# Tests moved into an idle wait, a branch moved ahead of the last step, a bias product split in two, and two tile sums moved to TensorE

**Trace summary.** One profiled execution on the slowest core, in us unless ns is written; L12 is line 12 of the kernel. 1 busy time (PEld: TensorE's weight loads), 2 busy tenths in 40 slices (PEclk: granted clock), 3 DMA queues, 4 the chain that ended last, 5 costly groups with the idle time before them and its releaser, 6 DMA issues.

```text
span 179.0 us, 2232 instructions; the slowest of 8 cores (171.2 to 179.0 us)
## 1 busy us (share of the span) xinstructions
PE 154.9 (87%) x749; PEld 113.1 (63%) x749; DVE 109.3 (61%) x277; ACT 78.7 (44%) x180; POOL 41.4 (23%) x59
## 2 busy tenths in 40 slices
PE   7999998999998639999969997779998999489940
PEld 5567866997775325767747332448886887358840
DVE  0099686776485666681178564382663878983184
ACT  2128775963133306521386775422454777012200
POOL 0042000222232449000001767302000254500000
PEclk9999999555599999955999999999999999999995
DMA  6999910000000007100000000000000000000001
GB/s 133 222 352 342 328 57 0 5 0 0 0 2 0 4 5 290 65 0 2 0 0 0 4 0 0 2 0 4 0 0 0 5 0 0 0 2 4 0 0 59
DMA packets 2880, 8.44 MB, mean 47 GB/s; under 512 B 352, under 2 KB 736, under 8 KB 2864
## 3 DMA queue, kind: packets, MB, share of 16 engines
q1 hardware_dynamic: 2576, 7.81, 13.7%
q10 hardware_dynamic: 288, 0.43, 1.1%
HBM read 7.97 MB, written 0.26 MB: 46 GB/s over the span
## 4 chain that ended last, share of the span: by engine, by line
PE 69%; DVE 16%; ACT 5%; issue 5%; POOL 2%; DVEq 0%; ACTq 0%; POOLq 0%
PE PS L412 11%; PE PS L781 5%; PE PS L543 5%; PE PS L470 5%; PE PS L466 4%; PE PS L527 4%; PE PS L708 3%; PE PS L606 3%; PE PS L697 3%; PE PS L592 2%; PE PS L698 2%; PE PS L785 2%; PE PS L524 2%; PE PS L660 2%; PE PS L788 2%
## 5 line engine op out<-in xcount | busy, mean ns | idle before, releaser
L466 PE MATMUL PS<-ADJH,ONR 128*128 128x512 f32 x70 | 23.0, 461 | 3.8 <-DVE arena L1410 1.6
L466 PEld LDWEIGHTS PS<-ADJH,ONR 128*128 128x128 f32 x70 | 13.7, 211 | 9.6 <-DVE arena L1410 2.0
L1051 POOL TENSOR_TENSOR arena<-arena,CC 128x512 f32<-128x512 f32 x8 | 8.4, 1046 | 32.5 <-DVE arena L1205 24.1
L1015 ACT ACTIVATE arena<-PS,WT 128x64 f32<-128x64 f32 x56 | 12.2, 329 | 5.2 <-PE PS L788 5.2
L1348 DVE TENSOR_REDUCE NMX<-PS 128x1 f32<-128x1024 f32 x8 | 9.7, 1224 | 5.5 <-PE PS L698 5.5
L527 PE MATMUL PS<-TG,OH 128*128 128x128 f32 x72 | 12.4, 304 | 0.0
L543 PE MATMUL PS<-XWHL,ADJH 128*128 128x130 f32 x63 | 11.8, 347 | 0.6 <-ACT ADJH L854 0.4
L527 PEld LDWEIGHTS PS<-TG,OH 128*128 128x128 f32 x72 | 12.2, 238 | 0.0
L606 PE MATMUL PS<-arena,CN 128*128 128x512 f32 x16 | 10.5, 741 | 1.7 <-POOL arena L1051 1.7
L543 PEld LDWEIGHTS PS<-XWHL,ADJH 128*128 128x128 f32 x63 | 10.5, 250 | 2.0 <-issue 1.0
L974 ACT ACTIVATE arena<-PS,NMX 128x1024 f32<-128x1024 f32 x8 | 8.9, 1116 | 6.2 <-DVE NMX L1348 6.2
(11 more groups left out here) (259 smaller groups left out, 336.7 us busy)
## 6 DMA issues: line engine op xcount, KB each, us to landing
RAW<-in_adj_tr SPq DMA_DIRECT2D x8, 512.0 KB, 12.4
arena<-in_l_weights SPq DMA_DIRECT2D x1, 1536.0 KB, 7.8
arena<-in_h_tr SPq DMA_DIRECT2D x2, 256.0 KB, 8.1
WT<-in_weights SPq DMA_DIRECT2D x1, 386.0 KB, 9.5
CN<-in_consts ACTq DMA_DIRECT2D x1, 257.0 KB, 6.6
arena<-in_x_tr SPq DMA_DIRECT2D x1, 256.0 KB, 4.7
HNAT<-in_h_nat SPq DMA_DIRECT2D x1, 256.0 KB, 8.0
XN<-in_x_nat SPq DMA_DIRECT2D x1, 256.0 KB, 16.3
```

The costliest lines, as they stand in the source:

```text
L466: pe.matmul(PS[:, bank, :], ONR[:, :], ADJH[:, 0, 0:HALF], start=True, stop=True)
L1015: ins = act.activation(PR[t][:, HALF + d * F:HALF + (d + 1) * F], PS[:, YPAIR[t % len(YPAIR)][1], d * F:(d + 1) * F], ACT.Copy, scale=wt(W ...
```

**Timings so far.**

| what | value |
| --- | --- |
| time, median of 3 (lowest to highest) | 182.44 us (180.96 to 184.51) |
| the profiled execution's own time; span of its slowest core, core 4 | 180.8 us; 179.0 us |
| spans of the eight cores | 176.0, 176.0, 172.6, 172.8, 179.0, 173.1, 171.2, 172.6 us |
| busy share of the span, core 4: PE, PEld, DVE, ACT, POOL | 87%, 63%, 61%, 44%, 23% |
| core 7, 31 to 40 us: DVE busy | 8.48 of 9 us |
| core 7, L1216, the remainder of the last adjacency tile | 1.69 us |
| core 7, DVE idle ahead of L1179 (end of the wait for the slot rows) | 2.04 us |
| core 4, L1313, the two subtractions | 0.69 and 1.40 us |
| granted clock 31 to 40 us: core 4; core 6 | 0.51; 1.00 |
| core 4, L338, first remainder of the first norm | starts 79.46, 0.29 us |
| core 4, L466, first filler behind the products of the third layer | starts 150.95 us |

**Reference program.**

```python
x = layernorm(x + L0(x, H, adj, ...)); x = layernorm(x + L1(x, adj, ...))
x = layernorm(x + L2(x, adj, embedding, weight, bias)); x = layernorm(x + L3(x, adj, ...))

# L0, hyperedges and industry
h = x @ W;  agg = einsum('ben,bnf->bef', alpha, h)
all_he = beta[..., None] * h[:, None] + (1.0 - beta[..., None]) * agg[:, :, None]
industry = einsum('nm,bmf->bnf', adj / deg, x @ W_ind)
g = einsum('bne,benf->bnf', coefs1, elu(all_he))
pair = stack([industry, g], axis=2)
coefs2 = softmax(tanh(pair @ fcW + fcb) @ av, axis=-1)
out = einsum('bnk,bnkf->bnf', coefs2, pair)
# L1: attention over nodes, then adj;  L3: twice relu(A z W)
# L2
w = einsum('nd,dkio->nkio', embedding, weight);  b = einsum('nd,do->no', embedding, bias)
x_g = [x, A x, 2 A A x - x];  out = einsum('bnki,nkio->bno', x_g, w) + b
```

**Patch.** Tests and remainder: the count of each node's hyperedges, its test and the remainder (now in halves) leave the slot loop and stand in VectorE's wait for the slot rows; ScalarE's first sum of low bits moves up, and two filling matmuls stand behind TensorE's slot rows. The flags are summed one slot earlier, and so is the last adjacency product. VectorE reads the flag and branches ahead of the last bending, not behind it. GpSimd's two operations that halve and add are dropped, and VectorE's two pairs become two operations. Half of the bias product moves behind the attention; the fillers around it change. In the third layer TensorE adds up tiles 5 and 7 by 17 matmuls with the identity each; VectorE folds tile 6 alone, GpSimd tiles 0 to 4.

```diff
@@ TensorE
-                    pe.wait_ge(adj_low, 1)
+                    pe.wait_ge(adj_low, 2)
...
                 ins.then_inc(sm_sum, 1)
+                keep_clock(2, 2)
...
-                between = {0: lambda: industry([6]), 1: lambda: industry([7]), 6: flags, 7: industry_low}
+                between = {0: lambda: industry([6]), 1: lambda: industry([7]), 5: flags, 6: industry_low}
...
-                keep_clock(3, 2)
+                keep_clock(6, 2)
...
-                    if h == 0:
-                        keep_clock(1, 6)
-                ins.then_inc(sc2_ready, 1)
-
+                        if t == NT - 1:
+                            ins.then_inc(sc2_ready, 1)
+                        elif t < NT - 2:
+                            keep_clock(1, 6)
+
+                def bias_part(q, bank):
+                    for t in (2 * q, 2 * q + 1):
+                        ins = pe.matmul(PS[:, bank, t * F:(t + 1) * F], EMBT[:, tile(t)], BIAS[:, :], start=True, stop=True)
+                    ins.then_inc(bo_ready, 1)
+
+                keep_clock(4, 4)
                 pe.wait_ge(emb_in, 32)
-                for q in range(PIECES):
-                    for t in (2 * q, 2 * q + 1):
-                        ins = pe.matmul(PS[:, 6, t * F:(t + 1) * F], EMBT[:, tile(t)], BIAS[:, :], start=True, stop=True)
-                    if q == PIECES - 1:
-                        ins.then_inc(bo_ready, 1)
-                    keep_clock(3, 4)
+                bias_part(0, 6)
+                keep_clock(3, 4)
+                bias_part(1, 6)
+                keep_clock(3, 4)
                 pe.wait_ge(ln_var, L_0 + 1)
-                keep_clock(3, 4)
+                keep_clock(4, 4)
...
-                keep_clock(8, 2)
+                keep_clock(5, 2)
+                bias_part(2, 3)
+                keep_clock(2, 2)
+                bias_part(3, 3)
...
+                def folded_here(t, bank):
+
+                    pe.wait_ge(pr_done, t + 1)
+                    if t < NT - 1:
+                        pe.wait_ge(ya_done, t + 1)
+                    pe.matmul(PS[:, bank, 0:F], ident, X3[:, t, :], start=True, stop=False)
+                    for d in range(D):
+                        ins = pe.matmul(PS[:, bank, 0:F], ident, PR[t][:, d * F:(d + 1) * F], start=False, stop=(d == D - 1))
+                    ins.then_inc(y_folded, 1)
...
-                keep_clock(4, 5)
-                pe.wait_ge(pr_done, NT)
-                keep_clock(5, 5)
-                pe.wait_ge(pr_half, NT)
-                keep_clock(5, 5)
-                pe.wait_ge(x3_sum, NT)
-                keep_clock(5, 5)
+                pe.wait_ge(pool_step, 1)
+                folded_here(5, 5)
+                folded_here(7, 6)
+                keep_clock(5, 1)
                 pe.wait_ge(ln_var, L_2 + 1)
-                keep_clock(6, 5)
+                keep_clock(4, 1)
@@ ScalarE
                 round_adj(4)
+                rest_of(1)
                 act.wait_ge(sm_sum, 1)
...
-                act.activation(BO[:, :, :], nodes(PS[:, 6, :]), ACT.Copy).then_inc(bo_out, 1)
+                act.activation(BO[:, 0:HT, :], nodes(PS[:, 6, :])[:, 0:HT, :], ACT.Copy).then_inc(bo_out, 1)
...
                 load_sqrt(act)
+                act.wait_ge(bo_ready, 4)
+                act.activation(BO[:, HT:NT, :], nodes(PS[:, 3, :])[:, HT:NT, :], ACT.Copy).then_inc(bo_out, 1)
                 norm_deviation(act, L_1)
@@ GpSimd
-                pool.wait_ge(ig_ready, 1)
-                pool.tensor_scalar(BO[:, :, :], BO[:, :, :], 0.5, None, ALU.mult).then_inc(ig_ready, 1)
-                pool.wait_ge(ig_ready, 2)
-                pool.wait_ge(xg_ready, 1)
-                pool.tensor_tensor(XN[:, :, :], XN[:, :, :], BO[:, :, :], ALU.add).then_inc(xg_ready, 1)
...
-                for t in range(NT - 1):
+
+                for t in range(5):
@@ VectorE
                 dve.tensor_scalar(HNAT[:, :, :], HNAT[:, :, :], 0.0, None, ALU.is_gt).then_inc(deg_ready, 1)
+                dve.wait_ge(deg_ready, 1)
+                link(dve, dve.tensor_reduce(DEGN[:, :], HNAT[:, :, :], AX.X, ALU.add))
+                dve.tensor_scalar(BAD[:, :], DEGN[:, :], float(SLOTS), None, ALU.is_gt)
+                link(dve, dve.tensor_scalar(BADS[:, :], DEGN[:, :], 0.0, None, ALU.is_equal))
+                link(dve, dve.tensor_tensor(BAD[:, :], BAD[:, :], BADS[:, :], ALU.add))
+                dve.tensor_reduce(BADM[:, :], BAD[:, :], AX.X, ALU.max).then_inc(bad_ready, 1)
+
+                def last_low(h):
+                    if h == 0:
+                        dve.wait_ge(adj_high, NT)
+                        dve.wait_ge(rest_seen, 1)
+                    dve.tensor_tensor(LASTL[:, half(h)], RAW[:, NT - 1, half(h)], bits(ADJH[:, NT - 1, half(h)]), ALU.subtract).then_inc(adj_low, 1)
+
+                last_low(0)
                 dve.wait_ge(sm_sum, 1)
                 dve.tensor_copy(SMR[:, half(1)], PS[0:RANKS, 3, :]).then_inc(sm_D, 1)
-                dve.wait_ge(deg_ready, 1)
-                link(dve, dve.tensor_reduce(DEGN[:, :], HNAT[:, :, :], AX.X, ALU.add))
+                last_low(1)
...
-                between = {0: coefficients, 2: last_low, 3: unfit, 5: rest_largest, 8: industry_nodes}
+                between = {0: coefficients, 5: rest_largest, 8: industry_nodes}
...
+                dve.wait_ge(many_ready, 1)
                 many = dve.value_load(many_i[0:1, 0:1], min_val=0, max_val=1)
                 with dve.If(many > 0):
...
+                with dve.If(many < 1):
+
+                    last = (SLOTS - 1) % 2
+                    bend(SLOTS - 1)
+                    dve.wait_ge(b_done, SLOTS)
+                    dve.wait_ge(acc_done, SLOTS - 2)
+                    dve.tensor_tensor(nodes(WB[last]), nodes(EB[last]), over_features(CC[:, SLOTS - 1, :]), ALU.mult).then_inc(last_step, 1)
+                    dve.wait_ge(last_step, 1)
+                    dve.wait_ge(acc_done, SLOTS - 1)
+                    dve.scalar_tensor_tensor(GN, nodes(PS[:, 6, :]), -1.0, nodes(WB[last]), ALU.add, ALU.add).then_inc(g_ready, 1)
...
+                link(dve, dve.scalar_tensor_tensor(X1[:, :, :], over_features(KAP[:, :]), 1.0, BO[:, :, :], ALU.add, ALU.mult))
+                dve.wait_ge(xg_ready, 1)
+                link(dve, dve.scalar_tensor_tensor(X1[:, :, :], X1[:, :, :], 0.5, XN[:, :, :], ALU.mult, ALU.add))
...
-                    if t:
+                    if t and t != 6 and t != 7:
                         folded(t - 1)
-                folded(NT - 1)
-                y = PR[NT - 1]
-                dve.wait_ge(pr_half, NT)
+                folded(6)
+                y = PR[6]
+                dve.wait_ge(pr_half, 6)
...
+                mark(dve.tensor_tensor(X3[:, 6, :], X3[:, 6, :], y[:, 0:F], ALU.add))
+                dve.wait_ge(x3_sum, 5)
+                dve.bn_stats(LN_ST[:, 4, :], X3[:, 4, :])
+                dve.wait_ge(y_folded, 1)
+                link(dve, dve.tensor_copy(X3[:, 5, :], PS[:, 5, 0:F]))
+                dve.bn_stats(LN_ST[:, 6, :], X3[:, 6, :])
+                dve.bn_stats(LN_ST[:, 5, :], X3[:, 5, :])
+                dve.wait_ge(y_folded, 2)
+                link(dve, dve.tensor_copy(X3[:, 7, :], PS[:, 6, 0:F]))
+                normalise_in_pieces(dve, X3, L_2, Z3, S_N, (7,))
```

More of the change, by code:

```diff
@@ L363, in program @@
             "bt_sum", "bt_done", "lc_ready", "lc_done", "cc_ready"))
-        ga_ready, m_done, z_done, e_done, b_done, w_ready, acc_done, gn_out, g_ready = (sem(s) for s in (
-            "ga_ready", "m_done", "z_done", "e_done", "b_done", "w_ready", "acc_done", "gn_out", "g_ready"))
+        ga_ready, m_done, z_done, e_done, b_done, w_ready, acc_done, last_step, g_ready = (sem(s) for s in (
+            "ga_ready", "m_done", "z_done", "e_done", "b_done", "w_ready", "acc_done", "last_step", "g_ready"))
         idr_ready, adj_high, adj_low, rest_seen, rest_max, rest_sum, rest_ready = (sem(s) for s in (
@@ L379, in program @@
             "pool_step", "w02_ready", "wh_ready", "wl_ready", "b01_ready", "a1n_ready", "b2_ready", "r2_high", "b2_low", "y_ready", "pr_done", "pr_half"))
-        ya_done, x3_sum, z3_ready, z4_ready, a2_high, a2_low = (sem(s) for s in (
-            "ya_done", "x3_sum", "z3_ready", "z4_ready", "a2_high", "a2_low"))
+        ya_done, y_folded, x3_sum, z3_ready, z4_ready, a2_high, a2_low = (sem(s) for s in (
+            "ya_done", "y_folded", "x3_sum", "z3_ready", "z4_ready", "a2_high", "a2_low"))
         spread_sum, feat_A, feat_D, high, low, turned, turned_A, turned_D, normed = (sem(s) for s in (
@@ L618, in _ @@
                         between[j]()
-                keep_clock(3, 2)
+                keep_clock(6, 2)
                 with pe.If(many[0] > 0):
-                    pe.wait_ge(gn_out, 1)
+                    pe.wait_ge(z_done, SLOTS)
                     pe.wait_ge(gen_z, 1)
@@ L742, in _ @@
                         ins.then_inc(a1n_ready, 1)
+                pe.wait_ge(bo_out, 2)
```

(33 more changed lines are left out.)

**After the run.** Run time went down by 7.0%.

The changed kernel takes 168.88 us, median of 4 runs (168.65 to 169.28), against 182.11 us of the kernel before beside it (180.96 to 184.51): a ratio of 0.930, 95% interval 0.9225 to 0.9369. The prediction's 172.3 us was 3.4 us too high, and its range of 166.5 to 178.8 us holds the time. The profiled execution took 168.78 us, its slowest core, core 1, spans 167.0 us. A median here counts all runs of its kernel, also those in which the cores of one die ran slower than those of the other (without them no median of a changed kernel moves by more than 0.5 us); a ratio counts only the other runs.

A forecast was written before the change was run, and what follows sets the result against it. A chain of waits, not a full engine, was taken to set the end around the last slot rows; 3.3 + 2.5 + 0.7 + 3 - 2.4 = 7.1 us, plus about 3 us from the clock, weighed: 182.4 to 172.3 us, range 166.5 to 178.8.

The forecast's parts named there:

- The fall in the slots: Half clock from 31 to 40 us costs core 4 some 6 us; two filling matmuls end it on all cores, 60%.
- The flags: Around the last slot rows, flags one step earlier remove waits of about 1.5 + 1.4 us on ScalarE and VectorE.
- The branch ahead of the last bending: Around the last slot rows, VectorE's branch ahead of the bending saves 0.4 us of TensorE's 0.9 us gap.
- The remainder and the tests in VectorE's idle wait: In the slots, moving 1.69 and 1.3 us from nearly full VectorE into a 2 us idle wait gives about 2.5 us.
- GpSimd's two operations: Removing GpSimd's two later operations undoubles a slowed subtraction: 0.7 us gained.
- The fillers among the score matmuls: Filling matmuls placed among the score matmuls lose 0.4 us.
- The bias: Bias matmuls hold TensorE until 83.86, 4 us after its first operand; fewer give back 2 to 4 us.
- The sums on TensorE: From 150.95, 34 small matmuls need 8.0 us on TensorE; the last tile's statistics come later, losing 2.0 us.
- The forecast way to the other side: Clock still falls at 31 and also during the small matmuls, so the last stage runs at half clock: 181 us.

**Why the time came out lower than predicted.**

**The main cause is the granted clock of TensorE, at two places.** The kernel before fell to half clock (1.2 GHz) behind the products that gather the slot rows, on three of eight cores of the profiled execution, and on all eight between the scores of the two-way softmax and the first norm. The change closes both falls. With the two filling matmuls behind the slot rows taken out of the changed kernel and nothing else, it took 175.69 instead of 168.88 us: 6.8 us. With the bias product put back whole behind the scores, without the fillers ahead of it, it took 173.5 us: 4.6 us. With the flags one slot later it took 172.14 us: 3.3 us. The old fold of the third layer took 166.94 us, 1.9 us less. That these four differences add up to 12.8 of the measured 13.2 us is no proof, as they leave out other steps and each holds what chance did to the slowest core elsewhere.

The traces give the account. The slowest core spans 179.0 us before and 167.0 us after. Of these 12.0 us, the fall in the slots is 6.8, the same stretch at full clock 4.8 (30.99 to 26.17 us, from a core that didn't fall there), the stretches from the scores to the attention 4.3, where the second fall went and fillers came in. Against them stand 1.75 us for the sums on TensorE, 0.2 us in the attention and 1.9 us ahead of the slots, where the slowest core after had half clock in the products that gather the slot rows (ten matmuls took 4.04 instead of 2.47 us).

Step by step:

- **The fall in the slots** was priced at 6 us for the slow core and entered with 60%, as about 3 us. It went on all cores, and is worth 6.8 us: before, the slowest core lost 6.8 us of its stretch from the slot rows' transposes to the transposes for the scores against a core at full clock (37.81 and 30.99 us). With the two fillers alone added to the kernel before, the fall went on all eight cores too, and it took 176.41 us against 180.1 beside it, 3.7 us less; one of the seven runs beside it took 176.34 us without the fillers, each of its cores at a mean clock of 0.936 or more (0.911 on the slowest core of the profiled execution), so the fall seems not to meet every execution. That two fillers in an idle time of 0.68 us hold the clock was right; the weight put on it is the largest part of the miss. Whether the idle time brings the fall or the narrow products (27 rows of output) ahead of it, no run separates. The Trainium skill, "TensorE: Matmul & The Clock Gate", "Part 1: The HAM clock gate", says that the activity monitor runs free of the kernel's start. That fits the runs: with the fillers out, two of eight cores fell (granted clock 0.64 from 31 to 40 us on one of them, 1.00 on a core that didn't), at one and the same program.
- **The flags** were priced at 1.5 + 1.4 us of waits. From the start of VectorE's first product for the last slot to its sum core 7 took 3.85 us before and 1.88 after, and the 1.44 us ahead of the first count operation are gone: 3.4 us. Undone alone it is 3.3 us in the time and 3.1 us in the stretch on two cores that kept full clock. Right, 0.5 us too small.
- **The branch ahead of the last bending** was to save 0.4 us. TensorE now starts 0.06 us after the bending's result instead of 0.90, but the bending starts 1.92 instead of 1.13 us after the first count operation: 0.84 saved, 0.79 paid. This step failed: the branch moved along one and the same chain of VectorE. From the start of the bending to its result it is now 2.40 instead of 2.86 us, as its second operation no longer meets one of GpSimd: 0.46 us that were not forecast.
- **The remainder and the tests in VectorE's idle wait** were to give 2.5 us. They left the slot loop, but VectorE's first product for the last slot came only 0.83 us earlier (19.98 instead of 20.81 us behind the transposes), because VectorE then waits for TensorE's gathered rows, 0.28 to 0.71 us in each of the later slots. This step failed: an engine at 8.5 of 9 us was taken for the only limit, and the next one, TensorE at 9.00 of 9, stood close behind it.
- **GpSimd's two operations** were to give 0.7 us by undoubling VectorE's second subtraction: 1.40 us before, 0.69 after. It holds. The Trainium skill, "GPSIMD Engine Reference", section 1, says that GpSimd's SBUF interfaces are shared with VectorE and contend with its operations of two SBUF inputs. This subtraction has two, and the trace agrees: 1.40 us beside a GpSimd addition of two inputs, 0.69 alone. (The first subtraction took 0.69 us although GpSimd's halving, with one input, ran beside most of it.)
- **The fillers among the score matmuls** were to cost 0.4 us. From the end of the second subtraction to the scores' tanh it is 2.42 instead of 1.13 us: 1.3 us. The step failed by size: six matmuls with a weight load each stand between the short ones. These fillers were not taken out alone.
- **The bias** was to give 2 to 4 us, 3 in the sum, because fewer matmuls hold TensorE. Its late start is gone (0.14 instead of 3.9 us behind the first operand), but not for that reason. With the product whole again the stretch from the scores' transposes to the first norm took 14.2 instead of 13.8 us on the three cores at full clock, 0.4 us more; on the five at half clock it took 17.3 to 17.5, and the next stretch grew as well, 4.9 us in all. This step missed the cause and was too small by 1.9 us. On those five cores the clock fell behind the whole block, though TensorE was busy through it; with the block split and the fillers ahead of it taken out it fell on none in that stretch.
- **The sums on TensorE** were to lose 2.0 us. They take 7.4 us for 68 records, 0.109 us each, and the stretch from the third layer's last product to the fourth layer's first matmul grew by 1.75 us, to 11.3. Right. With the old fold put back the same stretch took 9.6 to 10.2 us, the larger ones at half clock for a part of it, and the kernel 166.94 us.

So the terms without the fall in the slots came out at about 7.3 us against 7.1 in the sum, but by luck: the bias product gave 1.9 us more and the tests 1.7 us less, and the smaller misses cancel too. The branch, the tests, GpSimd's operations and the fillers among the scores were not undone alone; their sizes are read from the two traces.

The forecast way to the other side, a clock that also falls during these sums, did not come: the granted clock was 1.00 on all cores from 136 to 158 us.

**What to carry to other kernels.**

When the metric is the slowest core, compare the cores first: one and the same stretch at 31 and 38 us on two cores, with a granted clock of 1.00 and 0.50, points to the clock and not to a slow operation, and where the clock fell leads back to the gap that, here, two fillers closed. Look at every stretch: a third fall was left on the three slowest cores. Work taken out of a nearly full engine is worth only the distance to the next one (0.83 of 2.5 us here), and a branch that moves along its own chain is worth next to nothing (0.05 us). Narrow matmuls aren't free: price the clock behind them as well as their own time (0.4 us at full clock, 4.9 us with the fall).

**What the runs showed of the hardware.**

- The clock fell to half while TensorE's rows were busy 2.00 of 2 us, behind matmuls with one column and with 16 rows, on five of eight cores, with the bias product whole; with half of it there, on none in that stretch, with or without four fillers ahead.
- Two filling matmuls in an idle time of 0.68 us decided 6.8 us, but the clock falls without them only on some cores: three of eight in the profiled execution before, two of eight with the fillers taken out of the changed kernel.
- In the products that gather the slot rows, between 20 and 28 us, the clock fell to half on 3, 3, 1, 1, 0 and 0 of eight cores in the profiled executions of six kernels that are the same program up to there (the changed one and the five made from it); ten matmuls took up to 4.04 instead of 2.47 us.
- Matmuls of 64 columns that add up with one identity cost 0.109 us a record, nearly as much as with a new operand each time (0.118 us): the row of weight loads has one for each record, also for the same weights.
